# Moving the 24 row-wise loads of A from SyncE's queue to ScalarE's own queue

**Profiler page.** How to read it: one execution, slowest core, us unless ns; L and a number is a source line. 1 busy time by engine, 2 the same in 40 slices (tenths; PEclk the granted TensorE clock), 3 DMA queues, 4 the chain that set the end, 5 groups by cost and what they waited for, 6 DMA issues and landing times.

```text
span 1741.6 us, 19539 instructions
## 1 busy us (share of the span) xinstructions
PE 1729.5 (99%) x7788; PEld 1406.9 (81%) x7788; DVE 1172.2 (67%) x1220; ACT 993.9 (57%) x1271; POOL 0.2 (0%) x4
## 2 busy tenths in 40 slices
PE   9999999999999999999999999999999999999998
PEld 4477888888888888888888888888888888888886
DVE  6988797856555446555465547554497657899986
ACT  1466765344466457756564446554464446667775
POOL 0000000000000000000000000000000000000000
PEclk9999999999999999999999999999999999999999
DMA  9998986455655556455555646464656657999994
GB/s 378 420 386 329 376 328 247 164 188 199 217 218 196 190 193 256 160 198 215 198 185 206 221 173 265 167 215 175 229 208 219 225 209 295 370 361 354 381 381 173
DMA packets 66394, 438.40 MB, mean 252 GB/s; under 512 B 7040, under 2 KB 11264, under 8 KB 13952
## 3 DMA queue, kind: packets, MB, share of 16 engines
q1 hardware_dynamic: 62192, 434.93, 66.4%
q10 hardware_dynamic: 4112, 2.23, 0.4%
HBM read 435.03 MB, written 2.10 MB: 251 GB/s over the span
## 4 chain that ended last, share of the span: by engine, by line
PE 95%; DMA 2%; DVE 1%; SPq 1%; ACT 1%; issue 0%; DVEq 0%; ACTq 0%
PE ps_main L1203 18%; PE ps_main L1205 18%; PE ps_main L1204 18%; PE ps_part L1205 10%; PE ps_part L1204 10%; PE ps_part L1203 10%; PE ps_rows L1219 4%; PE ps_main L1209 3%; DMA land<-in_at 2%; PE ps_h L1213 1%; PE ps_h L1214 1%; PE ps_h L1215 1%; ACT pool L797 1%; DVE pool L1193 1%; PE ps_h L1205 0%
## 5 line engine op out<-in xcount | busy, mean ns | idle before, releaser
L1193 DVE TENSOR_TENSOR pool<-land,pool 128x2048 fp32r<-128x2048 f32 x362 | 825.5, 2288 | 411.3 <-ACT pool L797 280.7
L797 ACT CAST pool<-land 128x2048 fp32r<-128x2048 f32 x298 | 568.2, 1912 | 346.2 <-PE ps_part L1205 195.0
L1203 PE MATMUL ps_main<-pool,x_hi 128*128 128x512 f32 x1416 | 557.8, 394 | 0.8 <-DVE pool L1193 0.7
L1205 PE MATMUL ps_main<-pool,x_lo 128*128 128x512 f32 x1416 | 551.3, 389 | 0.0
L1204 PE MATMUL ps_main<-pool,x_hi 128*128 128x512 f32 x1416 | 551.2, 389 | 0.0
L1203 PEld LDWEIGHTS ps_main<-pool,x_hi 128*128 128x128 f32 x1416 | 266.0, 188 | 56.9 <-issue 1.8
L1205 PEld LDWEIGHTS ps_main<-pool,x_lo 128*128 128x128 f32 x1416 | 265.8, 188 | 55.4
L1204 PEld LDWEIGHTS ps_main<-pool,x_hi 128*128 128x128 f32 x1416 | 266.0, 188 | 54.3 <-issue 1.0
L1203 PE MATMUL ps_part<-pool,x_hi 128*128 128x512 f32 x760 | 300.0, 395 | 0.0
L1205 PE MATMUL ps_part<-pool,x_lo 128*128 128x512 f32 x760 | 295.9, 389 | 0.0
L1204 PE MATMUL ps_part<-pool,x_hi 128*128 128x512 f32 x760 | 295.8, 389 | 0.0
(11 more groups left out here) (131 smaller groups left out, 915.3 us busy)
## 6 DMA issues: line engine op xcount, KB each, us to landing
land<-in_at SPq DMA_DIRECT2D x321, 1024.0 KB, 4.9
land<-in_a SPq DMA_DIRECT2D x64, 1024.0 KB, 5.5
land<-in_a_rows SPq DMA_DIRECT2D x24, 1024.0 KB, 8.6
x_res<-in_x SPq DMA_DIRECT2D x7, 256.0 KB, 11.9
out<-h ACTq DMA_DIRECT2D x7, 256.0 KB, 5.4
land<-in_at SPq DMA_DIRECT2D x4, 256.0 KB, 5.6
agg<-in_xt SPq DMA_DIRECT2D x4, 256.0 KB, 13.6
h<-in_xt SPq DMA_DIRECT2D x4, 256.0 KB, 7.5
```

The costliest lines, as they stand in the source:

```text
L797: nc.scalar.copy(pool[:, HI[v], :], loaded(v)).then_inc(act_groups, 1)
L1193: nc.vector.tensor_tensor(pool[:, RAW[v], :], loaded(v), pool[:, HI[v], :].bitcast(F32), ALU.subtract).then_inc(lo_done, 1)
L1203: nc.tensor.matmul(bank[:, :], tile(hi, jt), block_hi, start=t.first and j == 0, stop=False)
L1205: return nc.tensor.matmul(bank[:, :], tile(lo, jt), block_hi, start=False, stop=t.final and j == GJ - 1)
```

**Old kernel.**

| | before |
|---|---|
| median of 3 runs | 1743.48 us (1743.33 to 1743.65) |
| profiled execution's own time | 1743.37 us |
| its span in the profile | 1741.6 us |
| TensorE busy | 1729.5 us (99%) |
| VectorE busy | 1172.2 us (67%) |
| ScalarE busy | 993.9 us (57%) |
| DMA share, 30 to 150 us | 1.02, 1.01, 0.94, 0.97 in four stretches of 30 us |
| DMA share, 150 to 300 us | 0.83, 0.88, 0.85, 0.69, 0.84 in five stretches |
| 24 row-wise loads, SyncE's queue | issued from 39.9 to 266.6 us, 1 MB each |
| issue to landing of these | 4.7 / 8.6 / 20.6 us (least, median, most) |
| granted clock of TensorE | 1.00 in every stretch up to 420 us |

**Computes.**

```python
x = _layernorm(x + _L0_gnn_ref(t, x, adj, alpha, W, b))         # diffusion: needs the row sums of A
x = _layernorm(x + _L1_gnn_ref(x, adj, W_self, W_neigh))        # mean over neighbours: row sums
x = _layernorm(x + _L2_gnn_ref(x, v, adj, adj, ...))            # five products with A, an MLP after each
x = _layernorm(x + _L3_gnn_ref(x, adj, W_in, W_out))            # A @ X and A.T @ X: row and column sums
...
out_degree = A_prime.sum(axis=1)
inv_deg = jnp.where(out_degree == 0.0, 0.0, 1.0 / out_degree)
```

**Change tried.** The 24 row-wise loads leave SyncE's list. In `Plan`, each puts an entry "issue" of assumed cost 450 ns into ScalarE's list at the moment at which the load would have been issued; ScalarE then waits until the buffer is free and issues the transfer on its own queue. Since `Plan` now sees ScalarE as occupied for those moments, its lists for all engines are made anew with that cost.

```diff
@@ class Plan
     SPLIT_HALF, WHOLE_HALF = 1362, 1716
+    ISSUE = 450
@@ def load(self)
             self.load_end = max(self.t + self.LATENCY, self.load_end) + self.LOAD + more
             self.at["landed", v] = self.load_end
+            if v >= NV:
+                self.put("ACT", self.ISSUE, ("issue", v), ("issue", v))
             self.loads += 1
@@ block.sync
             for v in SEQ:
+                if v >= NV:
+                    continue
                 wait_free(sp, PLAN.before_raw[v], RAW[v])
-                if v >= NV:
-                    sp.dma_start(land[:, RAW[v], :], a_rows[v - NV]).then_inc(raw_in[RAW[v]], 16)
-                    continue
                 vis = VISITS[v]
@@ block.scalar
+                elif what == "issue":
+                    v = which[0]
+                    wait_free(act, PLAN.before_raw[v], RAW[v])
+                    act.dma_start(land[:, RAW[v], :], a_rows[v - NV]).then_inc(raw_in[RAW[v]], 16)
                 elif what == "x0":
```

**After the run.** Run time went up by 0.56%.

The changed kernel takes 1752.46 us (median of 4 runs, 1750.59 to 1755.3) against 1743.4 us before: a ratio of 1.0056, with a 95% interval of 1.0043 to 1.0068, so 9 us slower. The profiled execution is the slowest of the four, 1755.3 us; its span is 1753.5 us.

A forecast was written before the change was run, and what follows sets the result against it. TensorE was taken to bound the kernel from 40 to 300 us; moved issues and waits were off its path, so the sum was 0 us, about +-1 us, on 1743.5 us: 1744 us, between 1740 and 1752.

The forecast's parts named there:

- What bounds the kernel: From 40 to 300 us: TensorE, with 248 us of matmuls and epilogue products in most of the 12 us left.
- faster landings: TensorE from 40 to 300 us: about 1 us to win at most, as its ready blocks hardly ever run dry.
- The step that failed: SyncE to ScalarE: 24 issues of 0.33 us and their waits move, transfers stay the same; sum 0 us, about +-1 us.
- The strongest way to the other side: ScalarE stops at issues, TensorE runs dry; a third of 35.6 us gives 1755 us; slower by over 0.2%: 0.28.
- The lists made anew: Plan for all engines: may shift gaps in later stages, "some more" beyond about +-1 us, with no size given.
- The range: Whole kernel: 1744 us, between 1740 and 1752; within 0.2%: 0.58, faster 0.14, slower 0.28.

**Why the prediction was wrong.**

- **What bounds the kernel.** The prediction said that TensorE bounds the stretch from 40 to 300 us, where the moved loads lie, and hardly ever runs dry, and that faster landings could win 1 us at most. The first held of the kernel before (idle of 0.5 us in front of its largest group), and no run was faster. But it was read as a reserve, and it was none: how many finished blocks TensorE has in hand stands in no busy time. In the changed kernel TensorE ran dry for 1.8 us at 133 us, 2.7 us in three gaps up to 193 us, and 3.75 us at 265 us.
- **The step that failed.** The prediction said that the 24 MB "stay the same" and "share the same 16 DMA engines", so that only issue time and waits move, with a sum of 0 us. The bytes did stay the same. What moved is the order of landing, and that is the main cause of the loss. On one queue a block issued first landed first. On two, a row-wise load, which feeds only ScalarE's sums for a degree, overtook blocks that feed TensorE: with the same lists of work for the engines, blocks issued from 170 to 182 us landed after 15.0 us (median) instead of 12.9, the row-wise loads after 9.9 instead of 13.9, and TensorE's three gaps behind them came and went with that. Where a sum stood in ScalarE's list ahead of the next copy, the sharing hurt the other way: a load issued at 247 us landed after 12.0 us beside SyncE's block of the same moment, and after 8.1 us ahead of it. With that load and one other given back to SyncE, TensorE's gap fell from 3.75 to 0.46 us and the kernel from 1752.5 to 1749.8 us.
- **The strongest way to the other side** was said to be that ScalarE stops at an issue and its copies come late, at 1755 us. TensorE did run dry, and the size was near, but not for that reason. At the 24 issues ScalarE stood 10.6 us in all, 4.8 and 2.5 us at the worst two. At the one, its next copy waited for a block that landed at 248 us either way; giving the other back left the gaps behind it (0.4, 1.0 and 1.3 us). With lists made for a cost of 330 ns for an issue ScalarE stood only 1.4 us, and the kernel took 1753.6 us; with the old lists and the second queue it stood 17.3 us, and the kernel took 1745.05 us. And with the old lists and an idle GpSimd as issuer 1749.6 us were measured.
- **The lists made anew** (the order in which each engine does its work, as `Plan` makes it) were allowed for as "some more". Alone, with SyncE as issuer, they took 1745.0 us, and the queue alone, with the old lists, 1745.05 us: 2 us each. Together they are 9 us. With only the first 12 transfers moved the kernel took 1746.5 us, so most of the extra lies in the second half. With the last 6 given back to SyncE (1750.7 us) the gap at 265 us shrank to 0.29 us and the three before it stayed; with the 6 before them given back (1750.2 us) those three were gone and the late one stayed. These two times overlap in scatter with the changed kernel's, and that there are two places is read from the gaps.
- **The range.** The prediction's 1744 us was the before-time with the harm left out; the measured 1752.46 us lies just above its 1752.

The Trainium skill, DMA: Bandwidth & Descriptors, section Issuing engines are not separate DMA queues, says that transfers started by different engines run on the same 16 engines and interleave, and that a second issuer saves only the sequencer's time. The traces agree: the share of DMA from 40 to 100 us was 1.00 before and 0.99 after, and the 24 issues of 0.33 us saved on SyncE bought nothing. The same page, section Queues, rings and completion order, says that each DMA engine goes round the queues that have work, a packet at a time. By that rule a short queue gets as large a part as a long one, and the trace agrees: from 178 to 189.1 us SyncE's queue, with three to five blocks waiting, landed two (185.0 and 189.1 us), and ScalarE's, with one or two, landed two as well (183.7 and 188.9 us).

Why overtaking costs 2 us with the old lists and 7.5 us with the new ones (1745.0 to 1752.5 us) is known in part. At the late place the old lists don't bring the two loads together: the row-wise one was issued at 244.4 us, 2.4 us ahead of SyncE's next block, and landed after 4.9 us; the new lists issue both at 247.1 us. At the earlier place the landings were as late with the old lists (the same five blocks 14.2 us in the median, 11.5 us in the kernel before), and yet TensorE waited 0.5 us in all from 135 to 300 us, as in the kernel before, so it probably had more finished blocks in hand, which no run measures. Why the new lists would leave it fewer stays open. It isn't the one cost of 450 ns, since lists made with 330 ns took 1753.6 us; nor the wait of SyncE for the sum of the last load but one, which ended at 269.7 us, after TensorE's last gap at 265 us. How much of the loss is standing, sharing and lateness wasn't separated beyond the loads named above.

**What to carry to other kernels.**

One queue is also an order: while the DMA engines are full, a second queue lets what is wanted late overtake what is wanted next. Whether that costs seems to depend on the stock in front of the engine that bounds the kernel: the same lateness was free under one order of work and cost microseconds under another. Before moving transfers to another queue, look at the time from issue to landing in that stretch (here 8 to 18 us instead of 4.8), and ask who waits for what is overtaken. A bottleneck engine without idle time says nothing of the stock in front of it: compare how many of its instructions fall into equal stretches of the two traces, and the loss shows where it arises.

**What the runs showed of the hardware.**

- While both queues held blocks of 1 MB, each landed one about every 5 us, however many waited on it (185.0 and 189.1 us on SyncE's, 183.7 and 188.9 us on ScalarE's); one queue alone landed one every 2.5 us (180.8, 183.3, 185.8 and 188.3 us, with the six transfers of that stretch back on SyncE). So the blocks of the shorter queue fared best: of those issued from 170 to 182 us they took 9.9 us from issue to landing and those of the fuller queue 15.0 us; on one queue they took 13.9 and 12.9 us.
- In every trace of this case each queue landed its 1 MB blocks in the order of their issue; across the two queues that order did not hold.
- With the 3.75 us in which TensorE stood still, its granted clock fell in the profiled execution, to a mean of 0.83 from 260 to 270 us, below. Matmuls at the level of 1.2 GHz followed each other after 0.43 us instead of 0.23. At a third of 10 us at half speed that is about 1.7 us by estimate, which may be part of why this execution is 3 us above the median. With two loads given back the gap was 0.46 us and the clock stayed at 1.00. The rows are from the changed kernel (the stretch from 260 to 270 us: busy time of each engine, clock, DMA share, GB/s; then the chain) and last from the kernel with the two loads given back.

```profile
260.00:270.00 10.00, 6.25 (x22) 4.77 (x21) 5.48 (x5) 9.60 (x13) 0.00 (x0) 0.83 0.30 107
```

```profile
266.28 0.43 PE ps_main L1210
266.71 0.43 PE ps_main L1211
```

```profile
260.00:270.00 10.00, 9.54 (x43) 7.53 (x42) 4.45 (x3) 6.32 (x9) 0.00 (x0) 1.00 0.55 205
```

- Runs of the kernels with large gaps also scatter more: 1750.6 to 1755.3 us in four runs of the changed kernel, 1742.5 to 1744.4 us in twenty of the one before.
